# A decoder layer on one core: value and logit products with their weights held, one causal pass, another turn order

### What does this kernel compute?

```python
# attention with decay: x is (32, 256, 256)
queries, keys, values = x @ q_w, x @ k_w, x @ v_w          # 64 channels each
scores = (queries @ keys.T) * decay ** (diff - 1) * (diff > 0)
x = layernorm(x + (scores @ values) @ o_w.T * out_scale)
# self attention (causal), cross attention to 120 context rows, a relu layer, layer norms between
x = layernorm(x + xattn(x, ctx_1024, ...))
# routed feed-forward: 16 blocks of 64 hidden units, the best 4 of each row are kept
prob = softmax(x @ router_w.T + router_b); mask = top_k(prob, 4)
x = layernorm(x + relu(mask * (x @ w1.T + b1)) @ w2.T + b2)
```

### Which lines change?

The values of the retention are computed transposed: the weights are the stationary operand and 256 rows of x stream past, four matmuls of 256 columns in place of four of 128 and four of 64. VectorE adds the two halves into `vT_f`, one transpose turns it, and VectorE (before: GpSimd) makes its low part. The router logits are made in the same way: four matmuls of 256 columns in place of eight of 32 and 16, a copy with the bias by ScalarE, one transpose, one adding reduction. The two additions of the causal tile become one matmul of 256 columns. The turn order is rotated by a turn, with a few steps exchanged; in the first turns the weight products, loads, roundings and mask tiles come in another order, and `spin` has other counts.

```diff
@@ qkv, sc on TensorE
-                for c in range(TC):
-                    at = S + QV * c
-                    for k in range(KC):
-                        pe.matmul(pA[:, at:at + QV], x_hi[:, k, cols(c)], qkv_w[:, k, QV:QL], ...)
-                        mm = pe.matmul(pA[:, at:at + CH], x_lo[:, k, cols(c)], qkv_w[:, k, QV:QV + CH], ...)
+                for k in range(KC):
+                    terms += [(qkv_w[:, k, QV:QL], x_hi[:, k, :]), (qkv_w[:, k, QV:QL], x_lo[:, k, :])]
+                product(pA[:, S:2 * S], terms).then_inc(s["qkv_mm"], 1)
...
+                pe.transpose(pA[:, 384:512], vT_f[:, :], ident[:, :]).then_inc(s["sc_mm"], 1)
@@ s_ on TensorE
-                pe.matmul(pB[:, 256:384], ident_r[:, :], causal_r[:, :], start=False, stop=True)
...
-                pe.matmul(pB[:, P:256], ident_r[:, :], causal_r[:, :], start=False, stop=True).then_inc(s["s_mm"], 1)
+                pe.matmul(pB[:, P:384], ident_r[:, :], causal_r[:, :].unsqueeze(1).broadcast_to([P, 2, P]),
+                          start=False, stop=True).then_inc(s["s_mm"], 1)
@@ lg, lt on TensorE
-                for c in range(TC):
-                    at = 2 * NBLK * c
-                    for k in range(KC):
-                        pe.matmul(pE[:, at:at + 2 * NBLK], x2T_hi[par][:, k, cols(c)], rw_both[:, k, :], ...)
-                        mm = pe.matmul(pE[:, at:at + NBLK], x2T_lo[par][:, k, cols(c)], rw_both[:, k, 0:NBLK], ...)
+                for k in range(KC):
+                    terms += [(rw_both[:, k, :], x2T_hi[par][:, k, :]), (rw_both[:, k, :], x2T_lo[par][:, k, :])]
+                product(pE[:, 0:S], terms).then_inc(s["lg_mm"], 1)
+            def lt(b, par):
+                after(pe, s["logit_T"], b + 1)
+                pe.transpose(pE[:, 256:256 + P], logit_T[:, :], ident[:, :]).then_inc(s["lt_mm"], 1)
@@ lt on ScalarE
+                after(act, s["lg_mm"], b + 1)
+                for c in range(TC):
+                    part = slice(2 * NBLK * c, 2 * NBLK * c + 2 * NBLK)
+                    a = act.activation(logit_T[part, :], pE[0:2 * NBLK, c * P:c * P + P], ACT.Identity,
+                                       bias=rb_col[0:2 * NBLK, :])
@@ sl on VectorE
+                after(dve, s["vh"], b + 1)
+                dve.tensor_tensor(v_both[:, :, CH:2 * CH], values(pA), v_both[:, :, 0:CH].bitcast(F32), ALU.subtract)
@@ first turns on TensorE
+            pe.wait_ge(made["ident"], 3)
+            spin(0, {0: 8})
             pe.wait_ge(loaded["attn"], 16 * 5)
...
-                spin(b, {0: 9})          # qkv
+                spin(b, {0: 1})
-                spin(b, {0: 9, 1: 2})    # sc
+                if isinstance(b, int) and b == 0:
+                    keys_weight()
+                spin(b, {1: 2})
...
+                if isinstance(b, int) and b == 0:      # ret
+                    context_weight()
-                if isinstance(b, int) and b == 0:      # out1
-                    weights()
@@ the turn order of TensorE after
+        ("out1", 1), ("h3", 5), ("pv", 2), ("z3t", 3), ("lg", 4), ("ctx", 1), ("lt", 4), ("w1", 3), ("y0", 5),
+        ("x1t", 1), ("y1", 5), ("zt", 2), ("qkv", 0), ("mt", 4), ("cs", 2), ("g", 1), ("h0", 4), ("sc", 0),
+        ("cpt", 2), ("s", 1), ("h1", 4), ("cpv", 2), ("v", 1), ("ret", 0), ("h2", 4), ("x2t", 3), ("pt", 1),
```

More of the change, by code:

```diff
@@ L30 @@
     "tensor": [
[3 rows of a table removed]
[3 rows of a table added]
     ],
     "scalar": [
[4 rows of a table removed]
[4 rows of a table added]
     ],
     "vector": [
[3 rows of a table removed]
[3 rows of a table added]
     ],
     "gpsimd": [
-        ("cpv", 7), ("ln5", 8), ("ln3", 7), ("out1", 5), ("pv", 6), ("xs", 4), ("w1", 7), ("ln4", 7),
-        ("ln2", 6), ("sc", 4), ("x2sum", 7), ("y1", 9), ("cx", 4),
+        ("ln2", 3), ("x2sum", 4), ("cx", 1), ("y1", 6), ("cpv", 3), ("ln5", 4), ("ln3", 3), ("out1", 1),
+        ("pv", 2), ("xs", 0), ("w1", 3), ("ln4", 3),
     ],
@@ L102, in decoder_kernel @@
         w2_hi, w2_lo = sb("w2_hi", [P, FC, E], F32R), sb("w2_lo", [P, FC, E], F32R)
-        rw_sb, rw_both = sb("rw_sb", [P, KC, NBLK]), sb("rw_both", [P, KC, 2 * NBLK], F32R)
-        rb_row = sb("rb_row", [P, NBLK])
+        rw_sb, rw_both = sb("rw_sb", [P, KC, NBLK]), sb("rw_both", [P, KC, P], F32R)
+        rb_col = sb("rb_col", [P, 1])
         def each(row):
@@ L197, in decoder_kernel @@
         logit = sb("logit", [P, TC, NBLK])
+        logit_T = sb("logit_T", [P, P])
         lmax = sb("lmax", [P, TC])
@@ L232, in decoder_kernel @@
         REST = {n: i + 1 for i, n in enumerate(("qkv_lo", "o_lo", "o_lo2", "M_lo", "Wcv_lo", "v_lo", "W1_lo", "rw_lo"))}
-        FFN_REST = {n: i + 1 for i, n in enumerate(("w1_lo", "w2_lo"))}
+        FFN_REST = {"w1_lo": 4, "w2_lo": 8}
         s_x = [sem(f"s_x{i}") for i in range(2)]
@@ L241, in decoder_kernel @@
             "cpt_mm prcT prcTl rsumc cpv_mm csum h2g h2 x1c z3t_mm z3h z3l w1_mm fpre fsum z4g z4b x2p x2b "
-            "x2t_mm x2Th x2Tl lg_mm logit prob top struck mt_mm maskT y_mm ysum").split()
+            "x2t_mm x2Th x2Tl lg_mm logit_T lt_mm logit prob top struck mt_mm maskT y_mm ysum").split()
         s = {n: sem(f"s_{n}") for n in names}
@@ L309, in first_loads @@
                     fetch(coef[:, :, n * CH:(n + 1) * CH], rows(w), "attn")
-                load(0, 0)
+                sp.dma_start(xT_sb[0][:, :, :], xT[0].rearrange("(k p) t -> p k t", p=P)).then_inc(s_xT[0], 16)
                 fetch(raw["a"][:, :, :], rows(WqT), "M")
                 fetch(raw["b"][:, :, :], rows(WkT), "M")
+                fetch(b1_rest, fb1.rearrange("(c m) -> c m", m=P), "b1")
                 sp.wait_ge(made["decay"], 8)
@@ L319, in first_loads @@
                 sp.dma_start(mirror, hankel).then_inc(made["pow_dma"], 16)
-                fetch(b1_rest, fb1.rearrange("(c m) -> c m", m=P), "b1")
                 fetch(raw["c"][:, :, :], rows(WcqT), "Mc")
                 fetch(raw["d"][:, :, :], rows(WckT), "Mc")
+                sp.dma_start(ctx_sb[0][:, :, :], ctxT[0].rearrange("(k p) t -> p k t", p=P)).then_inc(s_ctx[0], 16)
+                sp.dma_start(x_sb[0][:, :, :], x[0].rearrange("(t p) e -> p t e", p=P)).then_inc(s_x[0], 16)
                 fetch(Wcv_sb[:, :, :], rows(Wcv), "xattn")
@@ L332, in first_loads @@
                 fetch(b2_row[:, :], fb2.partition_broadcast(P), "rows")
-                fetch(rb_row[:, :], rb.partition_broadcast(P), "rows")
+                sp.wait_ge(made["fills"], 6)
+                fetch(rb_col[0:NBLK, :], rb.rearrange("(n o) -> n o", o=1), "rows")
                 fetch(rw_sb[:, :, :], rows(rwT), "rows")
@@ L385, in _, with blocks @@
             pool.tensor_copy(power_of[:, :], power_step[:, :]).then_inc(made["power_of"], 1)
+            pool.memset(ident[:, :], 0.0).then_inc(made["ident"], 1)
+            pool.wait_ge(made["ident"], 1)
+            pool.affine_select(out=ident[:, :], in_=ident[:, :], compare_op=ALU.not_equal, fill=1.0, base=0,
+                               pattern=[[-1, P]], channel_multiplier=1).then_inc(made["ident"], 1)
+            pool.wait_ge(made["ident"], 2)
+            pool.tensor_copy(ident_r[:, :], ident[:, :]).then_inc(made["ident"], 1)
+            def blocks(c):
+                ex = expand[c * P // TC:c * P // TC + NBLK, :, :]
+                pool.wait_ge(made["expand"], 3 * c + 1)
+                pool.memset(ex.bitcast(F32), -BIG).then_inc(made["expand"], 1)
+                pool.wait_ge(made["expand"], 3 * c + 2)
+                pool.affine_select(out=ex, in_=ex.bitcast(F32), compare_op=ALU.is_ge, fill=0.0, base=0,
+                                   pattern=[[P, FC], [1, P]], channel_multiplier=-BLK).then_inc(made["expand"], 1)
+                pool.wait_ge(made["expand"], 3 * c + 3)
+                pool.affine_select(out=ex, in_=ex.bitcast(F32), compare_op=ALU.is_ge, fill=0.0, base=BLK - 1,
+                                   pattern=[[-P, FC], [-1, P]], channel_multiplier=BLK).then_inc(made["expand"], 1)
+            pool.memset(expand[:, :, :].bitcast(F32), 0.0).then_inc(made["expand"], 1)
             pool.wait_ge(loaded["scal"], 32)
@@ L405, in _ @@
             pool.memset(k_lo[:, :].bitcast(F32), 0.0).then_inc(made["fills"], 1)
+            pool.memset(rb_col[:, :], 0.0).then_inc(made["fills"], 1)
+            pool.memset(logit_T[:, :], 0.0).then_inc(made["fills"], 1)
+            pool.memset(rw_both[:, :, :].bitcast(F32), 0.0).then_inc(made["fills"], 1)
             pool.memset(causal_r[:, :].bitcast(F32), 0.0).then_inc(made["ident"], 1)
-            pool.wait_ge(made["ident"], 4)
+            pool.wait_ge(made["ident"], 5)
             pool.affine_select(out=causal_r[:, :], in_=causal_r[:, :].bitcast(F32), compare_op=ALU.is_ge, fill=-BIG,
                                base=0, pattern=[[-1, P]], channel_multiplier=1).then_inc(made["ident"], 1)
-            pool.tensor_copy(ident_r[:, :], ident[:, :]).then_inc(made["ident"], 1)
+            pool.wait_ge(made["ident"], 6)
```

(138 more changed lines are left out.)

8 lines of the change are left out of this document (1 added, 7 removed), and 17 rows, old and new, of the table TURN.

### What did one profiled run look like?

The page is one execution under the profiler, slowest core; times in us unless marked ns, Lnnn a source line. Parts: engine busy times, 40 slices in busy tenths (PEclk is TensorE's granted clock), DMA queues, the critical chain, the costliest instruction groups (busy, mean ns, idle before and its releaser), DMA issues.

```text
span 987.7 us, 23413 instructions
## 1 busy us (share of the span) xinstructions
PE 948.6 (96%) x7925; PEld 933.3 (94%) x7925; DVE 754.6 (76%) x2134; ACT 629.6 (64%) x1584; POOL 659.2 (67%) x1161
## 2 busy tenths in 40 slices
PE   5987999999999999999999999999999999999896
PEld 4776999999999999999999999999999999999786
DVE  2667888878887787788788778888877888788652
ACT  2656766666667666667676676767666666765542
POOL 3578767666766776677667766766776676676651
PEclk9999999999999999999999999999999999999999
DMA  6310001111110011111001111110011111000000
GB/s 182 106 54 28 28 8 32 38 38 39 38 38 23 18 37 37 37 37 37 21 16 37 37 37 37 37 33 14 26 37 37 37 37 37 11 1 12 12 23 22
DMA packets 41378, 34.91 MB, mean 35 GB/s; under 512 B 12744, under 2 KB 41072, under 8 KB 41328
## 3 DMA queue, kind: packets, MB, share of 16 engines
q1 hardware_dynamic: 41328, 34.27, 11.3%
HBM read 25.85 MB, written 8.39 MB: 35 GB/s over the span
## 4 chain that ended last, share of the span: by engine, by line
PE 87%; ACT 2%; POOL 2%; DVE 2%; issue 1%; ACTq 0%; POOLq 0%; DVEq 0%
PE pH L821 18%; PE pH L803 18%; PE pV L540 9%; PE pB L540 7%; PE pC L540 5%; PE pD L540 5%; PE pA L540 5%; PE pH L806 3%; PE pB L692 2%; PE pC L651 1%; PE pD L651 1%; PE pE L651 1%; PE pA L599 1%; ACT work L1002 1%; PE pB L651 1%; PE pE L774 1%
## 5 line engine op out<-in xcount | busy, mean ns | idle before, releaser
L447 POOL TENSOR_TENSOR work<-work,g_row 128x512 f32<-128x512 f32 x96 | 123.4, 1285 | 175.8 <-ACT work L1002 175.8
L1002 ACT ACTIVATE work<-work,small 128x256 f32<-128x256 f32 x320 | 171.3, 598 | 24.2 <-POOL small L444 23.0
L803 PE MATMUL pH<-x2T_hi,w_hi 128*128 128x256 f32 x512 | 149.9, 293 | 2.2 <-DVE work L1276 1.5
L1110 DVE BATCH_NORM_STATS2 st<-work 128x6 f32<-128x256 f32 x384 | 144.7, 419 | 6.6
L821 PE MATMUL pH<-w_hi,hid_hi 128*128 128x256 f32 x512 | 145.3, 284 | 0.0
L440 POOL TENSOR_TENSOR small<-small,half 128x2 f32<-128x2 f32 x192 | 134.8, 702 | 15.0
L803 PE MATMUL pH<-x2T_lo,w_hi 128*128 128x256 f32 x512 | 144.1, 281 | 0.0
L803 PE MATMUL pH<-x2T_hi,w_lo 128*128 128x256 f32 x512 | 144.0, 281 | 0.0
L821 PE MATMUL pH<-w_lo,hid_hi 128*128 128x256 f32 x512 | 142.8, 279 | 0.0
L821 PE MATMUL pH<-w_hi,hid_lo 128*128 128x256 f32 x512 | 142.8, 279 | 0.0
L803 PEld LDWEIGHTS pH<-x2T_hi,w_hi 128*128 128x128 f32 x512 | 97.1, 190 | 3.0 <-issue 2.8
(11 more groups left out here) (237 smaller groups left out, 3136.2 us busy)
## 6 DMA issues: line engine op xcount, KB each, us to landing
x_sb<-in_x SPq DMA_DIRECT2D x32, 256.0 KB, 2.8
xT_sb<-in_xT SPq DMA_DIRECT2D x32, 256.0 KB, 3.0
out<-work SPq DMA_DIRECT2D x32, 256.0 KB, 2.3
ctx_sb<-in_ctxT SPq DMA_DIRECT2D x32, 120.0 KB, 2.1
work<-in_w1T SPq DMA_DIRECT2D x1, 1024.0 KB, 8.3
work<-in_w2T SPq DMA_DIRECT2D x1, 1024.0 KB, 10.8
work<-in_basisT SPq DMA_DIRECT2D x1, 256.0 KB, 3.9
work<-in_WqT SPq DMA_DIRECT2D x1, 256.0 KB, 4.3
```

What stands on the lines that cost most here:

```text
L447: pool.tensor_tensor(zg[:, :, :], z[:, :, :], each(g_row), ALU.mult).then_inc(s_g, 1)
L803: pe.matmul(pH[f % 2][:, cols(n, S)], lhs, rhs, start=(m == 0), stop=False)
L1002: a = act.activation(dst[:, c, :], src[:, c, :], ACT.Identity, scale=rstd[k][:, c:c + 1], bias=shift[k][:, c:c + 1])
L1110: t = dve.bn_stats(st[k][:, c, :], src[:, c, :])
```

### What were the times without the change?

| what | value |
|---|---|
| median of three runs | 988.54 us (988.36 to 989.17) |
| profiled execution: own time, span | 989.48 us, 987.7 us |
| granted TensorE clock, mean of the span | 0.993 |
| busy: PE, PEld, DVE, POOL, ACT | 948.6, 933.3, 754.6, 659.2, 629.6 us |
| matmuls | 7925 |
| 0 to 60 us: PE, ACT, DVE, POOL busy; granted clock | 44.89, 30.11, 25.48, 30.28 us; 0.94 |
| 900 to 988 us: PE busy; granted clock | 72.98 us; 0.96 |
| longest waits of PE in total | 7.8 us (first load), 3.5, 3.5, 3.1, 2.5 us |

### What was expected?

It took TensorE, busy all the time, as the bound: 0.21 + 0.28 + 0.04 = 0.53 us an item, 17 us over 32 items, and 2.5 us for start and end, so 988.5 - 17 - 2.5 = 969 us, range 964 to 977.

### Did it help?

The kernel now needs 1.5% less time.

The kernel after takes 973.32 us (972.86 to 974.63), the kernel before on the same chip 988.45 us: a ratio of 0.985, with a 95% interval of 0.9833 to 0.9867. That is 15.1 us less.

What follows compares the result with a forecast made beforehand.

Steps and rivals of the forecast that it cites:

- TensorE bounds the kernel, and what leaves its list leaves the time: TensorE, busy all 200 us from 500 to 700: work removed from its list shortens the time, unless a new wait opens.
- Logits 0.28 us an item: Router logit products on TensorE: eight at 0.11 us, 0.88 us, become four wide matmuls and a transpose, about 0.60 us.
- Values 0.21 us an item: Value products on TensorE: 0.81 us becomes about 0.60 us with four matmuls of 256 columns and a transpose.
- a new wait only as the unlikely other side: At the logits' transpose or values' low part, TensorE loses 0.65 us an item, 21 us: about 990 us; chance slower 0.05.
- The joined causal pass saves an estimated 0.04 us an item: Causal tile on TensorE, two additions joined into one matmul: 0.04 us less per item, part of the 0.53 us.
- Unchanged products cost what they cost before: TensorE products whose code stays: an unstated assumption, with no term in the sum.
- First turns, 2 to 4 us: Start of the kernel: weight products replace idle matmuls and waits, x is loaded and rounded first; 2 to 4 us gained.
- Less than 1 us lost at the end: End of the kernel: the logits' way to the mask is longer by a copy and a transpose; under 1 us lost.
- The exchanged order gives nothing by itself: Exchanged steps in the engines' turn lists: no term in the sum, so no gain or loss counted.

### Why was the prediction right, and where its terms were off?

A turn is one round of every engine's list of steps, and the 32 items take 32 turns and the few in which the list fills and drains. The main cause of the 15.1 us is that TensorE, busy without a gap, has a shorter list, and of that the router logits above all: with their old form put back alone, eight matmuls of 32 and 16 columns at 0.11 us each, the kernel took 981.7 us and not 973.3. That is 8.3 us, 0.27 us in each turn. The second tested part is TensorE's new start: with its first turns alone put back the kernel took 976.3 us, 3.0 us more. Each of these differences is uncertain by some 2 us. What follows judges the steps of the prediction, which gave 969 us with a range of 964 to 977.

- **TensorE bounds the kernel, and what leaves its list leaves the time.** Right for the logits. Between 500 and 700 us it is busy for 200.00 us in both kernels.
- **Logits 0.28 us an item.** Right: 0.27. The step rests on this, that a matmul of 16 columns took the same 0.11 us as a transpose of 128. The Trainium skill ("TensorE: Matmul & The Clock Gate", section "LDWEIGHTS (loading the stationary operand)") gives columns / 1.2 ns for loading the weights, so an estimate of 107 ns for 128 columns. The 0.11 us between two starts here is near it. That the load sets this distance is an inference, which no run tested.
- **Values 0.21 us an item, and a new wait only as the unlikely other side.** This is the step that failed. The products did shrink by 0.20 us a turn (1.60 to 1.40 us with the query and key products and the transpose). But with the old values put back alone the kernel took 975.0 us, and its turn was no longer than that of the kernel after (28.12 against 28.14 us). What took the gain away is a wait for the routing mask, 0.14 us in each turn. Two things made the mask come later on ScalarE, 0.42 us in all: the copy of the values' low half ahead of it is 256 wide now, and the change to the list of steps had moved the rounding of the context ahead of it. And TensorE, with fewer products to make, came for it some 0.3 us sooner, so 0.77 us of slack were used up. With the mask copied before the context, one exchange in ScalarE's list and the order from before the change, the wait went and the kernel took 969.0 us. With the old values alone it went too, with 0.46 us to spare. The prediction had looked for such a wait at the logits' transpose and at the values' low part, and expected the rest hidden because VectorE was idle for 19% of the time. ScalarE, where the wait arose, was idle for 32%. Idle time on average says nothing about the stretch in which a short chain must pass.
- **The joined causal pass saves an estimated 0.04 us an item.** Too small. The first of the two old matmuls cost 0.11 us and is gone. The second took 0.23 us with the product behind it, and the matmul of twice its width takes 0.24 us with the product behind it. That is 0.11 us a turn, some 3.5 us in all, by the distances between starts; no run put this step back alone.
- **Unchanged products cost what they cost before.** Taken for granted, and wrong: the output product (relu output by w2, 48 matmuls a turn) went from 5.64 to 5.84 us a turn. A new column of 4 bytes takes 32 bytes where a row of 64 had been, and by this most tiles behind it, which had begun at a multiple of 64 bytes, begin 32 bytes beside one. With all shared tiles at their old addresses the kernel took 969.2 us, with the column padded to 64 bytes alone 969.1 us, and the product 5.64 us a turn in both. So the layout cost about 4 us.
- **First turns, 2 to 4 us.** Right in size for TensorE's part, 3.0 us. Item 1's first product starts 4.8 us earlier (31.01 against 35.83 us), and 2.1 of these went with TensorE's part; loads and roundings were not tested apart.
- **Less than 1 us lost at the end.** Too small: the last four distances between the mask's transposes, of which there is one per item, add up to 92.6 us after and 90.8 us before, 1.8 us more, though a turn is shorter.
- **The exchanged order gives nothing by itself.** The sum had no term for it. On ScalarE the order had its part in the mask's wait of 4.3 us. On TensorE it goes with a gain: before the change, in nine turns, every second one from 347 to 805 us, TensorE stood ahead of the context product for 0.17 to 0.38 us, 1.9 us in all. Here is such a turn:

```profile
461.89 0.60 PE L651 MATMUL pD<-ident,work 128*128 128x128 f32 x4
...
463.31 0.36 PE L540 MATMUL pV<-Wcv_hi,ctx_hi 128*120 128x256 f32 x1
```

From the first transpose to the last row it is 1.42 us, and 1.25 us in the turns without it. After the change, with the logits between the two, all turns but the first are within 0.02 us of each other. What TensorE waited for the trace does not name; that the new order removed it is argued, not shown.

The tested parts are 8.3 + 3.0 + 1.7 - 4.1 = 8.9 us of 15.1, if they add: the logits, TensorE's start, the values with the mask's wait in them (1.7 us, within the uncertainty), and the layout. The causal pass (3.5 us) and the waits before the context (1.9 us), both read from the traces, make it 14.3. What is left is smaller than the uncertainty of the sum, and the new loads and roundings of the first turns, the loss at the end and small shifts in many rows are in it.

So the time came out 4.3 us above the sum. Two costs of about 4 us each were missing, the mask's wait and the layout. Against them stood some 2 us more from the causal pass than estimated and 2 us of old waits that went. That the time fell well inside the range is in part luck: without these two gains it would have been about 977 us, the range's upper end.

### What carries over to other kernels?

Where TensorE is full, count its matmuls before their columns. In these rows one of 16 columns and one of 256 stood 0.11 to 0.12 us from the next, so a product with few output columns was better turned round, with the wide operand streaming, even at the price of one transpose, and two narrow passes were better joined to a wide one. Before a copy on a helper engine is made wider or a step is moved ahead of another, look at what stands behind it in that engine's list and at the slack of that result, not at the engine's busy share; and remember that a shorter list on the full engine brings it to that result sooner. After any change to the list of tiles, compare the addresses of the untouched ones, and try small tiles padded to 64 bytes: here this was worth 4 us.

### What did the runs show of the hardware that was not expected?

- **The place of a tile within 64 bytes changes matmul time.** With the stationary operand `hid_hi`, `hid_lo` (and most other tiles) 32 bytes off, the 48 matmuls of the output product took 5.84 us a turn; on multiples of 64 bytes 5.64 us, at two different addresses. They run in two halves of 24. In the first, the distances between starts were an even 0.113 us before the change, and 0.116 to 0.125 us in a pattern that repeats every six matmuls after it; in the second they were 0.117 to 0.118 us before and have the same pattern after. Other products with moved tiles hardly changed (the hidden products, whose streamed operand had moved, 6.84 and 6.85 us a turn with and without the shift). Which operand matters, and why, was not settled. The Trainium skill ("SBUF — State Buffer", section "Door 1: The DMA port swizzle") speaks of 16-byte lines in SBUF, with a penalty for each access that crosses to a new one. A shift of 32 bytes leaves a tile's place within such lines as it was, so by that alone nothing should change. The measurement decides: it does.
- **A transpose's cost shows in the row behind it.** The last transpose of a group has 0.03 us to the next start and the product behind it 0.20 us; together that is the usual 0.11 + 0.12 us. Read alone, either row misleads.
- **The wait of 0.14 us for the mask is in no table of waits**, since a matmul's record of 0.28 us reaches past the next start, 0.12 us later. It is seen only in the distances between starts, and it was 4.3 us of the kernel.
